# A depthwise 7x7 convolution on TensorE: eight 38x32 tiles in full fp32 in place of whole-array products in split fp32r parts

## The diff under test

The rows of the image are cut into four blocks of 32. A matmul now takes the 38 input rows that a block needs, as the contraction, and makes 32 output rows. Channel `k` uses the lower 64 rows of TensorE and channel `32 + k` the upper 64; the four blocks use its four groups of 32 columns. So one step of the loop has two channels x four blocks, 7 horizontal taps each: 56 matmuls of 38x32 by 512 columns in float32, over 32 steps. One 38x32 matrix of taps serves all four blocks of a channel, so it is loaded once (four parts for all channels); GpSimd adds an identity to the middle tap, which puts the residual into the product. VectorE and ScalarE each copy one bank out. Each step issues eight loads of 38 rows x 4 images and two stores of 128 rows x 4 images; loads run six buffers deep. The split into high and low parts is gone.

```diff
-def cpe_bands(nc, name, src, bands, dst, size):
...
-                        act.activation(x_high[k][:], x[e][:, k], ACT.Copy).then_inc(cut[k], 1)
-                        act.activation(band_high[k][:], band[e][:, k], ACT.Copy).then_inc(cut[k], 1)
-                        split_low(pool, x_low[k][:], x[e][:, k], x_high[k][:]).then_inc(split[k], 1)
-                        split_low(pool, band_low[k][:], band[e][:, k], band_high[k][:]).then_inc(split[k], 1)
-                            products = ((band_high[k], x_high[k]), (band_high[k], x_low[k]), (band_low[k], x_high[k]))
-                            products = ((band[e][:, k], x[e][:, k]),)
-                            for q, (b, rows) in enumerate(products):
-                                mm = nc.tensor.matmul(a, b[:, dw, :], rows[:, :, dw:dw + W], start=(dw == q == 0),
-                                                      stop=(dw == 6 and q == len(products) - 1))
-                        dve.tensor_tensor(out[e][:, k], acc[k][:, 0:N * W].rearrange("h (m w) -> h m w", w=W),
-                                          x[e][:, k, :, 3:W + 3], ALU.add).then_inc(added[k], 1)
...
+def cpe_quarters(nc, name, src, taps, eye, dst):
+
+    H = W = SIZE[0]
+    NBLK, RB = 4, 32
+    K = RB + 6
+    KS = C // 2
+    XR, OR, RING, WQ = 6, 4, 4, 4
+    KW = KS // WQ
     s_v = src.rearrange("p (m c) h w -> h c (p m) w", m=2)
     d_v = dst.rearrange("p (m c) h w -> h c (p m) w", m=2)
+    rows = lambda g: slice(g * C, g * C + K)
     with ExitStack() as ctx:
+        sb = lambda nm, shape: ctx.enter_context(nc.sbuf_tensor(name + nm, shape, F32))
+        w = sb("w", [P, KS, 7, RB])
+        one = sb("eye", [P, RB])
+        x = [sb(f"x{k}", [P, NBLK, IMG, W + 6]) for k in range(XR)]
+        out = [[sb(f"out{k}{g}", [P, IMG, W]) for g in range(2)] for k in range(OR)]
+        acc = [[ctx.enter_context(nc.psum_tensor(f"{name}ps{k}{g}", [P, BANK], F32)) for g in range(2)] for k in range(RING)]
+        block, *v = ctx.enter_context(counted(nc, "centred", "summed", "copied_0", "copied_1", "eye_loaded",
+                                              *[f"w_loaded_{q}" for q in range(WQ)], *[f"x_loaded_{k}" for k in range(XR)],
+                                              *[f"stored_{k}" for k in range(OR)]))
+        centred, summed, copied, eye_loaded = v[0], v[1], v[2:4], v[4]
+        w_loaded, x_loaded, stored = v[5:5 + WQ], v[5 + WQ:5 + WQ + XR], v[5 + WQ + XR:]
+        there = lambda k: 0 <= k < KS
 
         @block.sync
         def _(sp):
+            def load_w(q):
+                for g in range(2):
+                    sp.dma_start(w[rows(g), q * KW:(q + 1) * KW], taps[:, g * KS + q * KW:g * KS + (q + 1) * KW, :, :])\
+                      .then_inc(w_loaded[q], 16)
+
+            def load(k):
+                reach(sp, summed, k - XR + 1)
+                for g in range(2):
+                    for b in range(NBLK):
+                        sp.dma_start(x[k % XR][rows(g), b], s_v[b * RB:b * RB + K, g * KS + k, :, :])\
+                          .then_inc(x_loaded[k % XR], 16)
+
+            def store(k):
+                for g in range(2):
+                    sp.wait_ge(copied[g], k + 1)
+                    sp.dma_start(d_v[:, g * KS + k, :, :], out[k % OR][g][:]).then_inc(stored[k % OR], 16)
+
+            for g in range(2):
+                sp.dma_start(one[rows(g), :], eye).then_inc(eye_loaded, 16)
+            load_w(0)
+            for k in range(KS + XR - 1):
+                if there(k):
+                    load(k)
+                if 1 <= k < WQ:
+                    load_w(k)
+                if there(k - XR + 1):
+                    store(k - XR + 1)
+            for k in range(OR):
+                sp.wait_ge(stored[k], 32 * (KS // OR))
+
+        @block.gpsimd
+        def _(pool):
+            pool.wait_ge(eye_loaded, 32)
+            for k in range(KS):
+                if k % KW == 0:
+                    pool.wait_ge(w_loaded[k // KW], 32)
+                for g in range(2):
+                    pool.tensor_tensor(w[rows(g), k, 3, :], w[rows(g), k, 3, :], one[rows(g), :], ALU.add).then_inc(centred, 1)
+
+        @block.tensor
+        def _(pe):
+            for k in range(KS):
+                pe.wait_ge(centred, 2 * k + 2)
+                pe.wait_ge(x_loaded[k % XR], 16 * 2 * NBLK * (k // XR + 1))
+                for g in range(2):
+                    reach(pe, copied[g], k - RING + 1)
+                for dw in range(7):
+                    for b in range(NBLK):
+                        for g in range(2):
+                            a = acc[k % RING][g][b * RB:(b + 1) * RB, :].rearrange("h (m w) -> h m w", w=W)
+                            mm = nc.tensor.matmul(a, w[rows(g), k, dw, :], x[k % XR][rows(g), b, :, dw:dw + W],
+                                                  start=(dw == 0), stop=(dw == 6))
+                mm.then_inc(summed, 1)
+
+        def evict(eng, copy, g):
+            for k in range(KS):
+                eng.wait_ge(summed, k + 1)
+                reach(eng, stored[k % OR], 32 * (k // OR))
+                copy(out[k % OR][g][:].rearrange("h m w -> h (m w)"), acc[k % RING][g][:]).then_inc(copied[g], 1)
+
+        @block.vector
+        def _(dve):
+            evict(dve, dve.tensor_copy, 0)
 
         @block.scalar
         def _(act):
+            evict(act, lambda o, i: act.activation(o, i, ACT.Copy), 1)
 
 
...
-                cpe_bands(nc, f"cpe{l}_", hx[l], a.band[l], cpe[l], SIZE[l])
+                cpe_quarters(nc, f"cpe{l}_", hx[l], a.band[0], a.eye, cpe[l])
             elif l < 3:
                 cpe_tiles(nc, f"cpe{l}_", hx[l], a.band[l], cpe[l], SIZE[l])
             else:
@@ -2288,6 +2265,15 @@
             h = g + dh - 3
             if 0 <= h < size:
                 out[h, :, :, g] = w[:, 0, dh, :]
+    return out
+
+
+def taps_of_rows(w, rows):
+
+    out = np.zeros((rows + 6, C, 7, rows), np.float32)
+    for o in range(rows):
+        for dh in range(7):
+            out[o + dh, :, :, o] = w[:, 0, dh, :]
     return out
 
 
@@ -2310,7 +2296,11 @@
         arrays[f"dec_w{i}"] = conv_taps(L("dec_w")[i])
     arrays["conv1_w"] = conv_taps(M("conv1_w"))
     arrays["conv2_w"] = conv_taps(M("conv2_w"))
-    for l in range(3):
+    arrays["band0"] = taps_of_rows(L("blk_cpe_w")[0], 32)
+    eye = np.zeros((38, 32), np.float32)
+    eye[3:35] = np.eye(32)
+    arrays["eye"] = eye
+    for l in range(1, 3):
         arrays[f"band{l}"] = bands(L("blk_cpe_w")[l], SIZE[l])
     for l in range(3, LEVELS):
         arrays[f"cpe_w{l}"] = both(L("blk_cpe_w")[l].reshape(C, 49))
@@ -2393,6 +2383,7 @@
         aps[name] = nc.dram_tensor(f"in_{name}", v.shape, mybir.dt.from_np(v.dtype), kind="ExternalInput").ap()
     a.x, a.conv0_w, a.d0_w, a.conv1_w, a.conv2_w = aps["x"], aps["conv0_w"], aps["d0_w"], aps["conv1_w"], aps["conv2_w"]
     a.dec_w = [aps[f"dec_w{i}"] for i in range(4)]
+    a.eye = aps["eye"]
     a.band = [aps[f"band{l}"] for l in range(3)]
     a.cpe_w = [None] * 3 + [aps[f"cpe_w{l}"] for l in range(3, LEVELS)]
     a.cpe_b, a.fc1_w, a.tab, a.raw = aps["cpe_b"], aps["fc1_w"], aps["tab"], aps["raw"]
```

More of the change, by code:

```diff
@@ L377, in _ @@
                     join(k)
-def cpe_bands(nc, name, src, bands, dst, size):
[L388 to L392, removed]
+def cpe_quarters(nc, name, src, taps, eye, dst):
[5 more added lines that the diff above has]
+    KW = KS // WQ
     s_v = src.rearrange("p (m c) h w -> h c (p m) w", m=2)
     d_v = dst.rearrange("p (m c) h w -> h c (p m) w", m=2)
-    images = [divmod(m, G) for m in range(IMG)]
+    rows = lambda g: slice(g * C, g * C + K)
@@ L397, in cpe_bands @@
     with ExitStack() as ctx:
[L398 to L410, removed]
@@ L411, in cpe_bands @@
-        zeroed = v[-1]
+        sb = lambda nm, shape: ctx.enter_context(nc.sbuf_tensor(name + nm, shape, F32))
[7 more added lines that the diff above has]
+                                              *[f"stored_{k}" for k in range(OR)]))
@@ L465, in _ @@
[L465 to L473, removed]
-                            products = ((band_high[k], x_high[k]), (band_high[k], x_low[k]), (band_low[k], x_high[k]))
-                        else:
-                            products = ((band[e][:, k], x[e][:, k]),)
-                        pe.wait_ge(added[k], START + it * 2 + e)
-                        a = acc[k][:, 0:N * W].rearrange("h (m w) -> h m w", w=W)
-                        for dw in range(7):
-                            for q, (b, rows) in enumerate(products):
-                                mm = nc.tensor.matmul(a, b[:, dw, :], rows[:, :, dw:dw + W], start=(dw == q == 0),
-                                                      stop=(dw == 6 and q == len(products) - 1))
-                        mm.then_inc(summed[k], 1)
```

## The computation

```python
def _conv(x, w, b, pad, groups=1):
    y = lax.conv_general_dilated(x, w, (1, 1), [(pad, pad), (pad, pad)],
                                 dimension_numbers=('NCHW', 'OIHW', 'NCHW'), feature_group_count=groups)
    return y + b[None, :, None, None]

def _block(x, l, K, p):
    C = x.shape[1]
    h = x + _conv(x, p['blk_cpe_w'][l], p['blk_cpe_b'][l], 3, groups=C)     # 7x7, one filter per channel
    h = _bn(_pw(h, p['blk_fc1_w'][l], p['blk_fc1_b'][l]), p['blk_fc1_g'][l], p['blk_fc1_be'][l])
    ...
```

## Baseline

| | |
|---|---|
| median of 3 runs | 7484.28 us (7481.96 to 7485.55) |
| profiled execution, its own time | 7488.87 us |
| span of its trace | 7487.0 us |
| granted TensorE clock, mean of the span | 0.908 |
| PE busy over the span | 5264.0 us (70%) |
| DVE, ACT, POOL busy | 5285.4, 4374.4, 4034.4 us (71%, 58%, 54%) |
| issue of the first load of the depthwise stage | 236.22 us from the start |
| its matmuls | 253.1 to 576.0 us |
| first matmul of the pointwise stage after it | 591.66 us |

### Profiler output for the unedited kernel

One profiled execution on the slowest core, in us unless ns is written; L12 is line 12 of the kernel. 1 busy time (PEld: TensorE's weight loads), 2 busy tenths in 40 slices (PEclk: granted clock), 3 DMA queues, 4 the chain that ended last, 5 costly groups with the idle time before them and its releaser, 6 DMA issues. The chain is left out here.

```text
span 7487.0 us, 88546 instructions
## 1 busy us (share of the span) xinstructions
PE 5264.0 (70%) x29972; PEld 1861.1 (25%) x30166; DVE 5285.4 (71%) x5866; ACT 4374.4 (58%) x4626; POOL 4034.4 (54%) x1476
## 2 busy tenths in 40 slices
PE   7896777677767677699677774325298747778897
PEld 2572111111111111132311122112032313255362
DVE  6214999899999899866299954634555648677696
ACT  2225999899999899877199951211111222345757
POOL 5562999899999899700099902103275425400000
PEclk9998999899999999999899987657699979899898
DMA  6566111111122100176700043123445968944545
GB/s 185 174 197 211 23 23 23 61 53 23 23 27 42 45 34 34 38 191 182 157 2 12 1 121 52 43 40 120 192 168 149 255 198 253 267 132 132 179 126 195
DMA packets 892919, 820.43 MB, mean 110 GB/s; under 512 B 448275, under 2 KB 778793, under 8 KB 866169
## 3 DMA queue, kind: packets, MB, share of 16 engines
q1 hardware_dynamic: 876280, 807.88, 38.4%
q10 hardware_dynamic: 16256, 7.62, 0.3%
HBM read 510.70 MB, written 304.65 MB: 109 GB/s over the span
## 5 line engine op out<-in xcount | busy, mean ns | idle before, releaser
L1265 POOL TENSOR_TENSOR ag_D<-ag_X 128x2048 f32<-128x2048 f32 (+15 forms) x940 | 2907.1, 3123 | 849.1 <-DMA ag_X<-h 726.0
L1329 PE MATMUL ag_slot<-ag_S,ag_w 128*128 128x512 bf16 x4768 | 1473.8, 391 | 841.1 <-DVE ag_J L1371 721.8
L1371 DVE TENSOR_TENSOR ag_J<-ag_J,ag_slot 128x1024 f32<-128x1024 f32 x1240 | 1455.7, 1216 | 154.3 <-PE ag_slot L1329 74.1
L1378 DVE SCALAR_TENSOR_TENSOR ag_J<-ag_slot,ag_J 128x1024 f32<-128x1024 f32 (+14 forms) x1640 | 1438.1, 930 | 0.0
L1296 ACT ACTIVATE ag_slot<-ag_D 128x1024 f32<-128x1024 f32 x1280 | 1308.5, 1025 | 178.8 <-DVE ag_J L1378 66.4
L1280 ACT ACTIVATE ag_A<-ag_D 128x2048 f32<-128x2048 f32 x640 | 1212.2, 1894 | 0.0
L1329 PEld LDWEIGHTS ag_slot<-ag_S,ag_w 128*128 128x128 bf16 x4960 | 287.5, 98 | 2261.8 <-DVE ag_J L1371 1300.8
L1322 PE MATMUL ag_dist<-ag_A,ag_given 128*32 128x512 f32 x5120 | 700.4, 620 | 98.2 <-ACT ag_A L1280 74.4
L274 POOL TENSOR_TENSOR dc_v<-dc_slab 128x1152 f32<-128x1152 f32 (+3 forms) x144 | 316.7, 2232 | 398.8 <-DMA dc_slab<-skip 302.7
L1288 ACT ACTIVATE ag_S<-ag_dist,ag_limit 128x512 bf16<-128x512 f32 x640 | 486.1, 759 | 1.4 <-PE ag_dist L1322 1.4
L274 POOL TENSOR_TENSOR c_v<-c_slab 128x1152 f32<-128x1152 f32 x96 | 245.4, 2585 | 389.7 <-DMA c_slab<-r 207.0
(11 more groups left out here) (224 smaller groups left out, 8203.1 us busy)
## 6 DMA issues: line engine op xcount, KB each, us to landing
ag_X<-h SPq DMA_DIRECT2D x18, 2048.0 KB, 12.3
xj<-ag_J SPq DMA_DIRECT2D x18, 2048.0 KB, 7.2
c_mul<-gated SPq DMA_DIRECT2D x128, 256.0 KB, 9.0
wa_x<-r SPq DMA_DIRECT2D x128, 256.0 KB, 2.9
u<-wa_x SPq DMA_DIRECT2D x128, 256.0 KB, 2.4
mn_x<-u SPq DMA_DIRECT2D x64, 512.0 KB, 5.4
cpe_band<-in_band SPq DMA_DIRECT2D x16, 1792.0 KB, 8.2
gr_hj<-h SPq DMA_DIRECT2D x168, 128.0 KB, 2.9
```

The lines of the kernel that those rows point to most:

```text
L1265: pool.tensor_tensor(self.tile_part(self.d[u % self.DEPTH][:], u, piece), self.span(g, axis, there, there + hi - lo), self.span(g, axis, l ...
L1329: mm = self.nc.tensor.matmul(self.slot[v % self.SLOTS][:, b, :], self.w[:, weights + 2 * h + b, :], self.s[u % 3][:], start=False, stop=Tr ...
L1371: dve.tensor_tensor(best, best, new, ALU.max).then_inc(self.dve_steps, 1)
L1378: dve.scalar_tensor_tensor(out=best, in0=self.slot_part(v, lo, hi), scalar=-1.0, in1=best, op0=ALU.mult, op1=ALU.max)\
```

## Expected

The prediction took TensorE to bound the stage, with SyncE's issue near. It summed 131 us from matmuls and 8 from the head, less 5 for waits, to 134 us saved: 7350 us, range 7335 to 7385 us.

## Timing with the edit

Change in run time: +3.8%.

The kernel takes 7764.82 us (median of 4 runs, 7761.93 to 7772.05) against 7483.12 us before (4 runs): ratio 1.0375, 95% interval 1.0362 to 1.0388. It is 282 us slower where 134 us faster was forecast. The trace places nearly all of it in the changed stage. Its loads start at 236.03 us as before (236.22), but the last bank is emptied at 849.71 us, not 576.39, which is 273 us later; the first matmul of the pointwise stage moves from 591.66 to 862.68 us, 271 us. The other 11 us gather in later stages that the change doesn't touch: about 4 of them by 5270 us, the rest after it. Their cause was not followed.

The account below looks back on a forecast made before the run.

Parts of the forecast that it names:

- Eight tiles run side by side in the time of four of conv0: Changed stage, TensorE: eight tiles side by side take the 857 ns of conv0's set of four; a two-channel step 6.0 us.
- TensorE's term: Changed stage: 6.0 us a step, 192 us for 32 steps against 323 us before, 131 us less.
- A load or store costs 0.51 to 0.71 us to issue: Changed stage, SyncE: the ten of a step, mostly smaller, issue in 4.5 to 6.5 us beside 6.0 us of TensorE.
- The stage's 40 MB fit into the time: Changed stage, DMA: some 208 GB/s over 192 us should fit, as 198 GB/s took 0.61 of the engines.
- The head of the stage shrinks by 8 us: From first loads to first matmul: about 9 us without the split and the large bands, 8 less.
- The stated way to a slower kernel: Changed stage: tiles overlap only four at a time, 383 us of matmuls, kernel 7536 us; chance of slower overall 0.05.
- The other stated risk: Changed stage: SyncE's issue bounds at 6.5 to 7 us a step, kernel 7365 to 7380 us; no separate chance given.
- 5 us of waits: Changed stage: 5 us added for steps that wait for a load.

## Review

### Why the prediction was wrong

The main cause of the measured 282 us: each input load brings 38 rows, and by its rate (41 GB/s, where a load of 41 rows ran at 20 and stores of 128 rows at up to 302) a transfer of 38 rows is carried by two of the sixteen DMA engines. The load takes 1.86 us, and the eight loads and two stores of a steady step hold SyncE's queue for 17.55 us, where TensorE needed 12.2. With the rows of a load raised from 38 to 48 (three blocks in four; the fourth as 32 and 6) the kernel went from 7764.8 to 7555.4 us, although it moved more bytes in more transfers; that is still slower than the kernel before (ratio 1.0092, 1.0072 to 1.0112). With 41 rows, a prime number, it went to 8214.4 us (one run). The second cause stands behind it: with 38 of 64 rows of each tile in use, the granted clock stayed at 0.50, 1.2 GHz, for the whole stage, even with the 48-row loads, where TensorE was busy for 100.00 of 100 us. Padding the contraction with zeros to 64 rows on top of the wider loads brought the clock to 1.00 and the kernel to 7403.6 us, faster than the 7482.1 us measured beside it for the kernel before (ratio 0.9894, 0.9878 to 0.9911). Padding alone, with the 38-row input loads kept, gave 7731.9 us (one run), and most of those 33 us come from the loads of the tap matrices, which have 64 rows then.

Point by point:

- Eight tiles run side by side in the time of four of conv0, the 3x3 convolution before the stage, 857 ns a set: right as a mechanism. With 64 rows filled, a step of seven sets took 6.27 us, 0.90 us a set. The step that failed is the clock under it. The price was taken from conv0, whose 64x64 tiles are full and ran at 0.96, and carried over to tiles of 38 rows, which got 0.50. That made TensorE's term 12.2 us a step in place of 6.0. The Trainium skill, TensorE: Matmul & The Clock Gate, "What's actually happening", has the gate follow how busy TensorE has been. The busy share of the profile didn't tell it here: it was 100% at half clock, and 85% at full clock with the rows filled. The measurement decides.
- A load or store costs 0.51 to 0.71 us to issue, smaller ones less, so the ten of a step take 4.5 to 6.5 us: wrong, and the costliest step of the prediction. They took 17.55 us. The price came from transfers of 128 rows. In the changed stage an issue took as long as the engines ahead of it needed to drain: a load of 38 rows is 152 packets, 76 on each of two engines, and took 1.86 us, 24.5 ns a packet. The prediction sized the transfers by bytes and never by rows to an engine.
- The stage's 40 MB fit into the time, since 198 GB/s had taken 0.61 of the engines: wrong for the same reason. It holds for sixteen engines; during the loads the trace showed 41 GB/s and 14.7% busy. A low average over sixteen engines hid two that never rested.
- The head of the stage shrinks by 8 us: wrong. The first matmul came at 266.2 us, 13 later than before. It waited for its eight input loads; the 16 loads of the first two steps took 39 us to issue, and the taps, also 38 rows, were ahead of them and landed only at 249.7 us.
- The stated way to a slower kernel (no more than four tiles at once, 7536 us) is not what happened. The other stated risk, issue at 6.5 to 7 us a step, named the right place at less than half its size.

By the sum of the prediction the stretch from the first matmul to the last eviction is 197 us, 32 steps of 6.0 us and 5 us of waits; measured are 583.5 us (266.2 to 849.7). The steady steps took 17.6 us and the early ones, which share the queue with the taps, up to 32. That difference of 387 us and the head, 21 us later than forecast, are 408 of the 415 us between forecast and result.

### What to carry to other kernels

Before a tile height is chosen, count how its transfers divide: as 38 and 41 rows did here, a row count with no large divisor up to 16 can leave most DMA engines idle, and loading a few rows too many can be far cheaper than loading the exact number. Price a matmul only from one that fills its tile alike, and read the granted clock beside it; when it stays at one half while TensorE is busy, try zero rows before another schedule. A low mean DMA share with an issuing engine that is never free points to few engines at work, not to spare bandwidth.

### What the runs showed of the hardware

- The time of a load went by the divisors of its row count: eight loads of 38 rows issued in 14.9 us, six of 41 rows and two of 38 in 28.7 us, and ten loads (six of 48, two of 32, two of 6) in 5.6 us. The rate was 18 to 21 GB/s in a load of 41 rows and 39 to 45 in one of 38.
- Stores of 128 rows, which reached 302 GB/s, wait in the same queue: two stores took 2.8 us behind 38-row loads, 0.93 us behind 48-row loads.
- With 38 of 64 rows filled, TensorE stayed at 1.2 GHz for the 385 us of the stage in the run with 48-row loads (256.6 to 642.0 us), without a gap from 350 us on to 550 and beyond, and ran at 2.4 GHz with 64 filled, same tiles, same column count. Tiles of 32 rows by 32 columns at level 2 had run at 0.98 in a stretch of the kernel before (4507 to 4517 us), so it is not the size of the tile. Which fill between 38 and 64 rows is enough, and whether it matters that 38 is no multiple of 32, was not tried.
- Putting the two channels in sequence lengthened a step from 11.9 us to 16.9, not to the 24 that four tiles at a time would take (14 sets of 1.71 us): the tiles of one channel overlapped in part with those of the other.
